# Three layer normalisations move from VectorE to ScalarE in a fused attention and expert kernel

**Profiler page.** How to read it: one execution, slowest core, us unless ns; L and a number is a source line. 1 busy time by engine, 2 the same in 40 slices (tenths; PEclk the granted TensorE clock), 3 DMA queues, 4 the chain that set the end, 5 groups by cost and what they waited for, 6 DMA issues and landing times.

```text
span 628.7 us, 15637 instructions
## 1 busy us (share of the span) xinstructions
PE 492.8 (78%) x4316; PEld 398.7 (63%) x4316; DVE 480.1 (76%) x2638; ACT 335.3 (53%) x926; POOL 362.6 (58%) x434
## 2 busy tenths in 40 slices
PE   0558898797987987988988888974199999999920
PEld 0335676565755755756766666653089999999920
DVE  5557787889999999999999999877545556565615
ACT  2316464454555645645546544443067788888820
POOL 6033644756676766766857767765425466555620
PEclk9999898989999999999999999986589999999975
DMA  9697999997977977977976975000222222222249
GB/s 204 180 240 165 211 296 258 245 250 172 213 205 166 220 198 159 216 207 154 226 200 141 238 193 116 20 15 23 67 60 65 64 73 71 68 72 66 66 109 291
DMA packets 151068, 97.50 MB, mean 155 GB/s; under 512 B 13002, under 2 KB 143512, under 8 KB 150984
## 3 DMA queue, kind: packets, MB, share of 16 engines
q1 hardware_dynamic: 146136, 87.45, 58.1%
q0 software_dynamic: 4416, 8.87, 4.6%
q10 hardware_dynamic: 432, 0.21, 0.1%
HBM read 68.34 MB, written 28.68 MB: 154 GB/s over the span
## 4 chain that ended last, share of the span: by engine, by line
DVE 31%; PE 31%; DMA 10%; issue 9%; ACT 4%; SPq 4%; POOL 2%; DVEq 1%; POOLq 0%; ACTq 0%
DVE score L884 7%; PE s_ps L1422 6%; PE m L1435 5%; DMA y_scr<-y_g,dest_i 5%; PE t_ps L1277 5%; DMA k_st<-part_scr 4%; PE c_ps L1287 3%; PE m L1355 3%; DVE qk_p L1116 2%; PE s_ps L1267 2%; PE s_ps L1263 2%; DVE stat L901 2%; DVE row L955 2%; ACT prob L648 1%; DVE top L884 1%
## 5 line engine op out<-in xcount | busy, mean ns | idle before, releaser
L884 DVE CUSTOM_DVE_ANT_0 score<-s_ps,score 128x128 f32<-128x128 f32 x512 | 133.2, 280 | 34.5 <-PE s_ps L1267 34.2
L520 POOL TENSOR_TENSOR score<-score,top 128x512 f32<-128x512 f32 x128 | 133.9, 1048 | 21.6 <-DVE top L884 20.9
L599 POOL DMA_INDIRECT y_scr<-y_g,dest_i x72 | 79.5, 1105 | 74.0 <-ACT y_g L768 53.1
L648 ACT ACTIVATE prob<-t_ps 128x512 f32<-128x512 f32 x128 | 75.9, 593 | 26.1 <-PE t_ps L1277 25.9
L1277 PE MATMUL t_ps<-ident_r,score 128*128 128x128 f32 x512 | 83.8, 287 | 1.9 <-DVE gamma L858 1.9
L760 ACT ACTIVATE hid<-s_ps,score 128x128 f32<-128x128 f32 x288 | 81.6, 373 | 0.2 <-PE s_ps L1422 0.2
L1422 PE MATMUL s_ps<-h_mt,score 128*128 128x128 f32 x576 | 78.7, 281 | 3.8 <-ACT h_mt L754 3.8
L1184 DVE COPY score<-w_e 128x1156 f32 x72 | 55.8, 775 | 33.2 <-issue 32.8
L1435 PE MATMUL m<-score,hid 128*128 128x128 f32 x576 | 76.4, 276 | 0.3 <-ACT hid L760 0.3
L1422 PEld LDWEIGHTS s_ps<-h_mt,score 128*128 128x128 f32 x576 | 71.5, 195 | 5.9 <-ACT h_mt L754 5.8
L529 POOL DMA_INDIRECT rows_scr<-row,slot_i x64 | 64.0, 1000 | 17.4 <-issue 15.9
(11 more groups left out here) (195 smaller groups left out, 1067.7 us busy)
## 6 DMA issues: line engine op xcount, KB each, us to landing
score<-in_bias_dram SPq DMA_DIRECT2D x64, 512.0 KB, 10.1
part_scr<-qk_p SPq DMA_DIRECT2D x64, 192.0 KB
q_st<-part_scr SPq DMA_DIRECT2D x16, 512.0 KB
k_st<-part_scr SPq DMA_DIRECT2D x32, 256.0 KB
rows_in<-rows_scr SPq DMA_DIRECT2D x72, 69.0 KB, 1.8
part_scr<-qk_p SPq DMA_DIRECT2D x32, 128.0 KB
w_e<-in_exp_w_dram SPq DMA_DIRECT2D x16, 256.0 KB, 6.3
score<-y_scr SPq DMA_DIRECT2D x6, 512.0 KB, 7.1
```

The source lines that it names most:

```text
L520: nc.gpsimd.tensor_tensor(sl, sl, top[:, n.ring(2), 4 * c:4 * c + 4].unsqueeze(2).broadcast_to((P, 4, P)), ALU.subtract).then_inc(g_sub, 1)
L599: nc.gpsimd.indirect_dma_start(y_scr[:, :], bass.IndirectOffsetOnAxis(ap=dest_i[:, n.ring(4):n.ring(4) + 1], axis=0), y_g[:, n.ring(4)], N ...
L648: nc.scalar.activation(prob[:, c % 2], t_ps[c % 2][:, :], ACT.Exp).then_inc(a_exp, 1)
L884: ins = nc.vector.tensor_tensor_reduce(score[:, n.ring(4), h, :], s_ps[c % 2][:, k * P:(k + 1) * P], score[:, n.ring(4), h, :], 1.0, -3.4e ...
```

**Timings so far.**

- runs, median (lowest to highest): 633.58 us (624.96 to 636.66)
- profiled execution: time, span: 630.75 us, 628.7 us
- PE busy: 492.8 us (78%)
- DVE busy: 480.1 us (76%)
- ACT busy: 335.3 us (53%)
- POOL busy: 362.6 us (58%)
- from 60 to 390 us: DVE, PE, ACT busy: 301.72, 284.51, 173.94 us of 330
- ACT `ctx_u<-c_ps` 128x512 (L655): x32, mean 596 ns
- ACT `y_g<-y_b,gate_m` 128x128, SBUF to SBUF with a scale (L768): x72, mean 404 ns

**Computes.**

```python
# layer 0
x = _ln(src) * (1.0 + scale) + shift              # normalisation 1 (x_n)
q, k, v = heads(x @ Wq + bq), heads(x @ Wk + bk), heads(x @ Wv + bv)   # 16 heads of 8
scores = q @ k.T / sqrt(8) + attention_bias       # bias is (32, 16, 128, 128)
probs = softmax(where(src_mask, -inf, scores))
x = x + (probs @ v) @ Wo + bo
h = _ln(x) * g2 + beta2                           # normalisation 2 (n_2)
x = x + _gelu2(h @ W1 + b1) @ W2 + b2
# layer 1
h = (x - mu) * rsqrt(var + 1e-05) * ln_g + ln_b   # normalisation 3 (z_3)
h = (h - m_t) * rsqrt(v_t + 1e-08) * gamma + beta # over tokens, styled by subject
gates, idx = top_k(softmax(h @ router_w), 2)
y = sum over the 2 of 8 experts of gate * (relu(h @ exp_w1 + exp_b1) @ exp_w2 + exp_b2)
return x + y
```

**Modification.** (x - mean) * rs becomes x * rs + (-mean * rs). DVE makes only -mean * rs, one element a partition (`minus_mean`), in the place where it applied the normalisation. ACT applies it with `scale` and `bias` at three places in its list: n_2 at the head of the slot, z_3 ahead of the third group's exponential, x_n behind the fourth. Consumers of the three tiles wait for ACT. DVE waits for ACT's n_2 before it overwrites the residual.

```diff
+            def norm(dst, src, rs, nb, done):
+
+                nc.scalar.activation(dst, src, ACT.Identity, bias=nb, scale=rs).then_inc(done, 1)
+
+            def norm_f(j):
+                r = j.ring(2)
+                act.wait_ge(x_loaded[r], 16 * (j.turn(2) + 1))
+                act.wait_ge(v_xn, 2 * j.v + 2)
+                wait(act, p_xt, j.v)
+                for b in range(2):
+                    norm(x_n[:, b], x_in[:, r, b], rs_f[:, r, b:b + 1], nb_f[:, r, b:b + 1], a_xn)
...
             def slot(s):
+                n = s.batch(3)
+                if n:
+                    r = n.ring(2)
+                    act.wait_ge(v_n2, n.v + 1)
+                    wait(act, p_n2, n.v)
+                    norm(n_2[:], res(n), rs_2[:, r:r + 1], nb_2[:, r:r + 1], a_n2)
                 n = s.batch(2)
                 if n:
                     act.wait_ge(p_pv, 4 * n.v + 4)
...
                     nc.scalar.activation(gate[:, 1:2], gate[:, 0:1], ACT.Tanh, scale=0.5).then_inc(a_gate, 1)
+                n = s.batch(4)
+                if n:
+                    r = n.ring(2)
+                    act.wait_ge(v_z, n.v + 1)
+                    wait(act, p_zt, n.v)
+                    norm(z_3[:], res(n), rs_3[:, r:r + 1], nb_3[:, r:r + 1], a_z)
                 if p:
                     exps(p, 2)
...
                 if p:
                     exps(p, 3)
-
+                if s.odd and s.pair(5):
+                    norm_f(s.pair(5))
+
+            norm_f(pair_at(0))
...
+            def minus_mean(dst, mean, rs, done):
+
+                nc.vector.tensor_scalar(dst, mean, rs, -1.0, ALU.mult, ALU.mult).then_inc(done, 1)
+
             def norm_f(j):
                 r = j.ring(2)
                 dve.wait_ge(g_rf, j.v + 1)
-                wait(dve, p_xt, j.v)
+                wait(dve, a_xn, 2 * (j.v - 1))
                 for b in range(2):
-                    nc.vector.tensor_scalar(x_n[:, b], x_in[:, r, b], mv_f[:, r, b, 0:1], rs_f[:, r, b:b + 1],
-                                            ALU.subtract, ALU.mult).then_inc(v_xn, 1)
+                    minus_mean(nb_f[:, r, b:b + 1], mv_f[:, r, b, 0:1], rs_f[:, r, b:b + 1], v_xn)
...
                     dve.wait_ge(g_r2, n.v + 1)
-                    wait(dve, p_n2, n.v)
-                    nc.vector.tensor_scalar(n_2[:], res(n), mv_2[:, n.ring(2), 0:1],
-                                            rs_2[:, n.ring(2):n.ring(2) + 1], ALU.subtract, ALU.mult).then_inc(v_n2, 1)
+                    wait(dve, a_n2, n.v - 1)
+                    minus_mean(nb_2[:, n.ring(2):n.ring(2) + 1], mv_2[:, n.ring(2), 0:1], rs_2[:, n.ring(2):n.ring(2) + 1],
+                               v_n2)
                 n = s.batch(4)
                 if n:
 
                     dve.wait_ge(p_dn, n.v + 1)
                     dve.wait_ge(g_b2, n.v + 1)
-                    wait(dve, v_z, n.v)
+                    dve.wait_ge(a_n2, n.v + 1)
                     nc.vector.scalar_tensor_tensor(res(n), m2[:, 0:P], 0.5,
                                                    x_2b[:], ALU.mult, ALU.add).then_inc(v_x3, 1)
...
-                    pe.wait_ge(v_xn, 2 * j.v + 2)
+                    pe.wait_ge(a_xn, 2 * j.v + 2)
...
-                    pe.wait_ge(v_n2, d.v + 1)
+                    pe.wait_ge(a_n2, d.v + 1)
...
-                    pe.wait_ge(v_z, d.v + 1)
+                    pe.wait_ge(a_z, d.v + 1)
```

More of the change, by code:

```diff
@@ L255, in build @@
         rs_2, rs_3, rs_t = (sb(n, [P, 2]) for n in ("rs_2", "rs_3", "rs_t"))
+        nb_f = sb("nb_f", [P, 2, 2])
+        nb_2, nb_3 = (sb(n, [P, 2]) for n in ("nb_2", "nb_3"))
         coef = sb("coef", [P, 3])
@@ L305, in build @@
                              "v_gelu", "v_x3", "v_z", "v_statt", "v_hf", "v_route", "v_pos"))
+        a_xn, a_n2, a_z = sem("a_xn"), sem("a_n2"), sem("a_z")
         v_gates = sem("v_gates")
@@ L356, in load_x @@
             def load_x(j):
-                wait(sp, v_xn, 2 * (j.v - 1))
+                wait(sp, a_xn, 2 * (j.v - 1))
                 settle(sp, j)
@@ L543, in slot @@
                     pool.wait_ge(v_x3, 4 * n.v + 4)
+                    wait(pool, a_z, n.v - 1)
                     nc.gpsimd.tensor_tensor(rs_3[:, n.ring(2):n.ring(2) + 1], mv_3[:, n.ring(2), 1:2], m_half[:, 0:1],
@@ L554, in slot @@
                     pool.wait_ge(v_x2, 4 * n.v + 4)
+                    wait(pool, a_n2, n.v - 1)
                     nc.gpsimd.tensor_tensor(rs_2[:, n.ring(2):n.ring(2) + 1], mv_2[:, n.ring(2), 1:2], m_half[:, 0:1],
@@ L566, in slot @@
                     pool.wait_ge(v_statf, 4 * j.v + 4)
+                    wait(pool, a_xn, 2 * (j.v - 1))
                     nc.gpsimd.tensor_tensor(rs_f[:, j.ring(2)], mv_f[:, j.ring(2), :, 1], m_half[:, 0:2],
@@ L1076, in slot @@
                     dve.wait_ge(g_r3, n.v + 1)
-                    wait(dve, p_zt, n.v)
-                    nc.vector.tensor_scalar(z_3[:], res(n), mv_3[:, n.ring(2), 0:1],
-                                            rs_3[:, n.ring(2):n.ring(2) + 1], ALU.subtract, ALU.mult).then_inc(v_z, 1)
+                    wait(dve, a_z, n.v - 1)
+                    minus_mean(nb_3[:, n.ring(2):n.ring(2) + 1], mv_3[:, n.ring(2), 0:1], rs_3[:, n.ring(2):n.ring(2) + 1],
+                               v_z)
                 scores(s.batch(0), 2)
```

**Effect.** Run time went up by 11.4%.

The changed kernel took 702.25 us (median, 700.35 to 703.58) against 633.34 us: a ratio of 1.114, 95% interval 1.106 to 1.122, so 69 us slower. One of the four runs of the kernel before, 636.66 us, lies over 1.5% above its fastest and is left out of that ratio; the medians as they stand give 1.109. The page of the profiled execution, span 701.7 us: busy shares in 40 slices (17.5 us each here), TensorE's granted clock in tenths (PEclk), and the chain that ended last.

What follows compares the result with a forecast made beforehand. The prediction took the loop as bound mostly by VectorE's chain of waits, with a TensorE stretch per slot; 1.4 + 0.65 + 0.3 - 0.4 = +1.95 us a pair over 15 pairs, about +29 us, gave 662 us (636 to 692, 8 in 10).

Steps and rivals of the forecast that it cites:

- the mechanism of the head: Slot head: ScalarE waits for VectorE's bias, routing rows land 1.6 us after VectorE's head, and TensorE waits for them.
- what the delay costs: TensorE's later start at the slot head: +1.4 us in one slot, 0.65 us in the other, after its gaps.
- z alone: ScalarE's last normalisation ahead of the third exponential: adds about 0.3 us a pair of slots.
- what VectorE gives back: Tail of VectorE's slot: the third normalisation gives back 2 x 0.2 us a pair.
- VectorE's wait before the residual sum: VectorE itself waits for ScalarE before its residual sum; falls inside the same delay, no size added.
- The way to a faster kernel: Batch loop: TensorE's gaps absorb ScalarE's delay, VectorE's shorter work saves 27 us, so 606 us; faster by over 2%: 0.07.

**Why the prediction was wrong in size and right in direction.**

The prediction said slower, 662 us with 636 to 692, by +1.95 us over a pair of an even and an odd slot. The kernel took 702.25 us, +69 us, and the pair grew by 5.4 us, from 23.9 to 29.3 us (slots 8 to 29, measured by VectorE's starts on the four groups of scores of a slot). Here the normalisations are counted as in the model, n_2 being the second; the prediction counts them by their places in ScalarE's list, n_2 first and x_n third.

**The main cause** of the 69 us is the place of the second normalisation in ScalarE's list. It stands at the head of the slot and needs a bias that VectorE makes only at its own head, which comes later. Behind it the context copy, the routing rows and the first exponential stand still, and TensorE waits for those. One bare wait of ScalarE for VectorE, put into the kernel before with no work moved, made it 679.37 us (ratio 1.068): 43 us. The changed kernel with this normalisation behind the first exponential took 640.96 us (ratio 1.012): about 61 of the 69 us came back with no instruction removed.

**Right: the mechanism of the head.** The prediction had ScalarE waiting, the rows landing 1.6 us behind VectorE's head, and TensorE going on then. In the trace TensorE went on 1.66 us after it, and ScalarE waited 86.1 us in all for the bias.

**Wrong: what the delay costs.** This is the step that failed: the sum counted the late head itself, 1.4 us in the odd slot and 0.65 us in the even one, and put nothing for what the late head sets off behind it. With the bare wait the ways from the first to the fourth group of scores grew by 1.7 us in the odd slot and 2.4 us in the even one, 4.1 us a pair where 2.05 was forecast. The slots show three parts of the cost, and two of them were not in the sum: a lower clock of TensorE, and hold-ups of VectorE's small instructions.

- The head itself, in the way from the first to the second group, was sized about right. VectorE waited there for the second group of scores 1.3 us in an even slot and 0.8 us in an odd one with the bare wait, against 0.1 us and nothing before. Where TensorE kept its full clock, this way took 3.7 us in even slots of the changed kernel (four slots) and 4.0 us in odd slots with the bare wait (nine slots), against 3.0 us before in both: +0.7 us and +1.0 us, where +0.65 and +1.4 us were forecast. So TensorE's gaps in the even slot took up what they were reckoned to.

- TensorE lost clock. From 60 to 390 us its granted clock was 0.92, against 0.98 before. In the changed kernel the way from the first to the second group took 4.7 to 4.9 us in the seven even slots in which the clock fell, and 5.95 us in four odd ones, against 3.0 to 4.4 us in the odd ones at full clock. Two even slots and two odd ones, from the first to the second group, with the granted clock behind the engines' busy times (PE, PEld, DVE, ACT, POOL):

```profile
192.73:196.42 3.69, 2.37 (x24) 1.90 (x25) 3.09 (x22) 3.34 (x8) 3.32 (x5) 1.00 0.99 279
341.24:345.94 4.70, 3.39 (x24) 2.61 (x25) 3.08 (x21) 3.52 (x8) 4.16 (x6) 0.75 0.91 257
206.38:210.52 4.14, 3.06 (x26) 2.43 (x27) 3.07 (x21) 3.31 (x9) 3.96 (x7) 1.00 1.08 177
324.94:330.89 5.95, 4.63 (x26) 3.40 (x27) 2.68 (x22) 4.02 (x9) 5.47 (x8) 0.71 0.93 178
```

  At 1.0 us in each of the seven and 1.5 us in each of the four, an estimate for this way is 13 us. The clock fell in other stretches too. After a wait of 1.75 us for z it was at half speed, 1.2 instead of 2.4 GHz, for some 3 us,

```profile
241.00:244.00 3.00, 1.35 (x15) 0.74 (x15) 2.96 (x14) 1.52 (x5) 1.73 (x2) 1.00 0.15 46
244.50:247.50 3.00, 3.00 (x19) 2.04 (x19) 1.35 (x7) 1.72 (x6) 0.00 (x0) 0.52 0.03 5
248.00:251.00 3.00, 2.22 (x22) 1.49 (x21) 2.93 (x13) 0.00 (x0) 1.58 (x2) 1.00 0.00 0
```

  and one group of transposes took 1.12 us at 245.36 and 0.66 us at 249.13. TensorE's busy time for the same instructions rose from 492.8 to 515.0 us over the kernel.

- VectorE's small instructions are held up by GpSimd. The two that make the coefficients of the normalisation over tokens went from 0.41 to 0.82 us a slot, and the one-hot instruction from 217 to 456 ns. They stand between the second and the third group of scores, with other small ones for the gate and its index, and the whole growth of that way goes with hold-ups. In every one of slots 8 to 29, in the kernel before, the changed one and the one with the bare wait, this way took 2.8 to 3.0 us if no small instruction in it took over 0.55 us, and 3.1 to 3.9 us if one did. The kernel before has a single such slot, with 3.7 us; the changed kernel has 21 of 22, and with the bare wait 20 of 22 are such. That is +1.0 us a pair in the changed kernel and +1.4 us with the bare wait, an estimate of 11 and 15 us over these 11 pairs. The one hold-up of the kernel before, and one of the changed kernel:

```profile
130.15 0.95 POOL L529 DMA_INDIRECT rows_scr<-row,slot_i  x1 [0.31 <-issue]
...
130.56 1.67 DVE L1029 TENSOR_TENSOR hot<-ix_f,iota_e 128x16 f32<-128x16 f32 x1
131.13 1.05 POOL L520 TENSOR_TENSOR score<-score,top 128x512 f32<-128x512 f32 x1
```

```profile
256.73 0.95 POOL L532 DMA_INDIRECT rows_scr<-row,slot_i  x1 [0.30 <-issue]
...
257.00 1.79 DVE L1107 SCALAR_TENSOR_TENSOR coef<-mv_t,coef,beta 128x1 f32<-128x1 f32 x1
...
257.71 1.05 POOL L523 TENSOR_TENSOR score<-score,top 128x512 f32<-128x512 f32 x1
...
258.82 0.49 ACT L740 ACTIVATE h_f<-h_t,coef 128x128 f32<-128x128 f32 x1 [1.60 <-DVE coef L1107]
```

  In both the instruction of VectorE began while GpSimd issued an indirect DMA and ended within 0.05 us of the subtraction behind it (258.79 and 258.76 us in the second). The Trainium skill, SBUF — State Buffer, "Who interferes with whom", says that a VectorE instruction with two SBUF inputs contends with a GpSimd instruction that reads SBUF, and that the one that comes second is blocked until the first is done. The common end agrees with that. By the recorded starts, though, VectorE's instruction was there 0.57 and 0.71 us ahead of the subtraction, so the subtraction alone doesn't explain the hold-up; that the indirect DMA held it until then is likely but not shown. The same section counts `tensor_scalar` among the forms that can take both ports, when its operands allow it, and the held-up 1.55 us of a two-element `tensor_scalar`, in the run with another form of the coefficient instructions, agrees. That run took 697.94 us and its hold-ups fell only in part, so it doesn't price them. The hold-ups aren't a root cause: with the normalisation late in the list the coefficient instructions are back at 0.41 us a slot.

No run changed the clock or the hold-ups alone. Their sizes are read from slots of one trace side by side.

**Half the size for z alone, and far more in company.** The prediction had 0.3 us a pair for ScalarE's third normalisation (z) ahead of the third exponential. Moved alone it cost 9 us, or 0.6 us a pair over 15 pairs. Its ratio adds to the head's: 1.077 for the second alone and 1.013 for the third alone, against 1.091 for both. But the way from the third to the fourth group grew by 1.65 us a pair in the changed kernel, of which 0.3 us also show with the bare wait. TensorE waited 40.0 us for z there, against 18.5 us with z moved alone; z stands behind the late coefficients in ScalarE's list.

**Wrong: what VectorE gives back.** The prediction took the bias instruction for 0.147 us and a gain of 0.4 us a pair at the tail, from the normalisation of the next input (the first one). The bias instruction takes 0.207 us, and the tail of the odd slot, from the fourth group to the next slot, fell only from 4.15 to 4.00 us. Nor did moving that normalisation pay: with it left on VectorE the kernel took 695.46 us (ratio 1.091, not 1.114). How much it costs isn't settled, nor why: by the times it is 7 us, by the ratios 14 us, and the two kernels were compared with different runs of the kernel before. Where the head isn't delayed no such cost shows: with all three normalisations on ScalarE and the second one late, the kernel is 5 us slower than before, not more than the 9 us with the third one alone.

**Wrong, without effect: VectorE's wait before the residual sum.** It is for a batch a slot older, and the sum began 0.14 us behind the bias instruction.

**The way to a faster kernel** was 606 us, if the shorter work of VectorE counted in full. Even with the head block gone the kernel stayed at 640.96 us, slower than before by 1.2% (0.5 to 1.9%). VectorE waited 46.5 us for scores there, against 34.2 us before, and TensorE 22.8 us for z, against 4.9 us: what VectorE saved turned into waits.

**What to carry to other kernels.**

- When work moves to an engine with slack, look at what stands behind it in that engine's fixed list, and whether its input is ready then. An engine at 53% busy can still be the wrong place at that point of its list: one wait with no work behind it cost 43 us here, and with the same instruction three places later in the list the whole change cost 5 us.
- A delay can be sized right where it arises and still be half of the cost. It shifts everything after it against the other engines. Look for short instructions of VectorE that will now meet long ones of GpSimd, and for new pauses of TensorE, behind which its clock may fall, and widen the range upward for them.
- Averages over slots hide such parts. Sort the slots of one trace by stretch: where they fall into two lengths, look for what the long ones have and the short ones lack.

**What the runs showed of the hardware.**

- An instruction on two elements a partition took from 0.14 to 1.6 us. Each of those over 1.3 us began while GpSimd issued an indirect DMA and ended with the subtraction on SBUF that GpSimd ran next. The median of the first coefficient instruction stayed at 150 ns in the changed kernel while its mean was 401 ns. The mean of a small instruction, set against its median, shows such hold-ups.

```profile
L1104 DVE TENSOR_TENSOR coef<-gamma,rs_t x32: 144/150/1542, 96.0 to 508.6; 128x2 f32<-128x2 f32 x32
```

  (minimum, median and maximum in ns.)
- After waits of 1.75 us for z and of about 3 us for the routing rows TensorE's granted clock fell to half for some 3 us in the traces of the changed kernel and of the one with the bare wait, and transposes took 1.1 instead of 0.66 us in it.
- A `tensor_scalar` from SBUF on one element a partition took 207 ns with two scalars, one of them from SBUF, where one with a single constant took 147 ns.
- ScalarE's 128x128 from SBUF to SBUF with scale and bias as vectors took 493 ns, against 404 ns for its copy with a scale alone.
